# Expert products, gelus and output pieces dealt anew over 16 layers, one low half moved forward, and unused wide products in the stages after the experts

### What does this kernel compute?

```python
x = x + attention_conv(_ln_c(x), ...)                  # ahead of the part looked at
t = t + moe(_ln_t(t), Wg, W1, b1, W2, b2)              # 8 experts, hidden 512, scores of the top 2, exact gelu
x = x + grouped_3x3_conv(_ln_c(x), kernel, bias)
t = t + rk4(_ln_t(t), W1, b1, W2, b2, W3, b3)

# moe: every expert works on every token
for e in range(E):
    h = gelu(xt @ W1[e] + b1[e])
    out = out + (h @ W2[e] + b2[e]) * scores[:, e:e + 1]

# rk4: starts from token 0 of each image; 255 steps, one after another
def _mlp(y): h = tanh(y @ W1.T + b1); h = tanh(h @ W2.T + b2); return h @ W3.T + b3
def _rk4_step(y): k1 = f(y); k2 = f(y + dt/2*k1); k3 = f(y + dt/2*k2); k4 = f(y + dt*k3)
                  return y + dt * (k1 + 2*k2 + 2*k3 + k4) / 6
```

### What was edited?

The 24 expert products are dealt in another pattern over the 16 slots, with one now in slot 0. The last four gelus go one slot later, the four output pieces one slot later. The convolution's 27 products are spread more evenly over their 12 slots. In `layer` one product with a low weight half moves ahead of the wait for the low half of the tanh, and one with a high weight half moves behind the first group's end; the number of products is the same, 24 ahead of the first signal to VectorE and 8 behind it. `keep_clock` adds a product of 512 columns into a bank that nobody reads then: in slots 4 to 10 and 15 of the statistics, in slots 0 to 3 of the convolution, and in every slot of the output steps and the plain steps.

```diff
-PER_SLOT = (0, 2, 2, 2, 1, 2, 2, 1, 2, 2, 2, 1, 1, 1, 2, 1)
+PER_SLOT = (1, 2, 2, 1, 1, 1, 2, 2, 2, 1, 2, 1, 1, 1, 2, 2)
...
-ACT_ORDER = {1: (0, False), 2: (0, True), 3: (1, False), 4: (1, True), 5: (2, False), 6: (2, True), 7: (3, False),
-             8: (3, True)}
-BIAS_SLOT, ACC_SLOT, PIECES, SCALE_SLOT = 12, SLOTS, 4, SLOTS + 7
+ACT_ORDER = {1: (0, False), 2: (0, True), 3: (1, False), 4: (1, True), 6: (2, False), 7: (2, True), 8: (3, False),
+             9: (3, True)}
+BIAS_SLOT, ACC_SLOT, PIECES, SCALE_SLOT = 12, SLOTS + 1, 4, SLOTS + 7
...
-CONV_PER_SLOT = (1, 1, 3, 4, 3, 4, 2, 1, 1, 1, 3, 3)
+CONV_PER_SLOT = (2, 2, 3, 3, 2, 2, 3, 2, 2, 2, 2, 2)
...
                 low((0, 1), range(MC))
                 pe.wait_ge(rk_hi, count(s, j, lay, 1))
                 low((2, 3), (0, 1))
+                low((2,), (2,))
                 late()
                 pe.wait_ge(rk_lo, count(s, j, lay, 0))
-                high((0, 1), range(MC), False)
+                high((0, 1), (0, 1, 2), False)
+                high((0,), (3,), False)
                 pe.wait_ge(rk_lo, count(s, j, lay, 1))
                 high((2, 3), (0, 1), True).then_inc(rk_p, 1)
-                low((2, 3), (2, 3))
+                high((1,), (3,), False)
+                low((3,), (2,))
+                low((2, 3), (3,))
                 high((2, 3), (2, 3), True).then_inc(rk_p, 1)
...
+            def keep_clock():
+                mm(PS[7][:, :], CKH[:, 0:128], CKL[:, 0:TILE], start=True, stop=True)
+
             def statistics(t, slot):
+                if 4 <= slot < 11 or slot == SLOTS - 1:
+                    keep_clock()
...
             def conv(t, slot):
+                if slot < CONV_START:
+                    keep_clock()
...
             def give(i, slot):
+                keep_clock()
...
             with pe.Fori(S_PLAIN, STEPS) as s:
-                step(s, False)
+                step(s, False, lambda slot: keep_clock())
```

### What does the profiler show before the change?

One profiled execution on the slowest core, in us unless ns is written; L12 is line 12 of the kernel. 1 busy time (PEld: TensorE's weight loads), 2 busy tenths in 40 slices (PEclk: granted clock), 3 DMA queues, 4 the chain that ended last, 5 costly groups with the idle time before them and its releaser, 6 DMA issues.

```text
span 3100.8 us, 197320 instructions
## 1 busy us (share of the span) xinstructions
PE 2857.4 (92%) x77206; PEld 2373.3 (77%) x77206; DVE 2362.2 (76%) x12645; ACT 1432.8 (46%) x8958; POOL 514.4 (17%) x641
## 2 busy tenths in 40 slices
PE   7689999999999999999999998999999999999998
PEld 3367777777777777777778887888888787787787
DVE  4757777777777777777777777777777777777777
ACT  5355555555555555555554334334333333333333
POOL 5112232232222322322221000000100000000000
PEclk8679999999999999999998667888755555555555
DMA  3000000000000000000000000000000000000000
GB/s 110 0 11 11 10 14 10 10 14 10 14 10 10 14 10 10 14 10 14 10 10 9 0 0 1 0 0 0 4 11 0 0 0 0 0 0 0 0 0 14
DMA packets 21975, 28.13 MB, mean 9 GB/s; under 512 B 4384, under 2 KB 12896, under 8 KB 21544
## 3 DMA queue, kind: packets, MB, share of 16 engines
q1 hardware_dynamic: 21928, 27.48, 2.9%
HBM read 25.24 MB, written 2.23 MB: 9 GB/s over the span
## 4 chain that ended last, share of the span: by engine, by line
PE 79%; DVE 9%; ACT 7%; issue 4%; ACTq 0%; DMA 0%; DVEq 0%; SPq 0%; POOLq 0%; POOL 0%
PE PSUM L598 30%; PE PSUM L604 25%; PE PSUM L648 10%; DVE PSUM L1186 6%; PE PSUM L589 6%; ACT HA L900 3%; ACT HB L900 2%; PE PSUM L622 2%; PE PSUM L678 2%; PE PSUM L664 1%; PE PSUM L436 1%; PE PSUM L656 1%; PE PSUM L430 0%; PE PSUM L468 0%; DVE HA L1199 0%
## 5 line engine op out<-in xcount | busy, mean ns | idle before, releaser
L1186 DVE TENSOR_REDUCE PSUM<-PSUM 128x32 f32<-128x64 f32 x4080 | 887.4, 232 | 304.8 <-PE PSUM L604 236.1
L598 PE MATMUL PSUM<-HA,RL 128*128 128x16 f16 x16320 | 734.1, 172 | 124.6 <-ACT HA L900 104.3
L598 PEld LDWEIGHTS PSUM<-HA,RL 128*128 128x128 f16 x16320 | 574.5, 100 | 347.2 <-ACT HA L900 340.0
L901 ACT ACTIVATE PSUM<-PSUM 128x32 f32<-128x32 f32 x4080 | 788.2, 195 | 0.0
L598 PE MATMUL PSUM<-HB,RLU 128*128 128x16 f16 x16320 | 732.3, 172 | 46.5 <-ACT HB L900 23.1
L900 ACT ACTIVATE HB<-PSUM 128x32 f16<-128x32 f32 x2040 | 403.1, 198 | 742.8 <-DVE PSUM L1186 742.8
L900 ACT ACTIVATE HA<-PSUM 128x32 f16<-128x32 f32 x2040 | 402.4, 198 | 735.9 <-DVE PSUM L1186 735.8
L604 PE MATMUL PSUM<-HA,RH 128*128 128x32 f16 x16320 | 688.6, 181 | 0.0
L604 PE MATMUL PSUM<-HB,RHU 128*128 128x32 f16 x16320 | 687.9, 181 | 0.0
L598 PEld LDWEIGHTS PSUM<-HB,RLU 128*128 128x128 f16 x16320 | 572.0, 100 | 132.9 <-ACT HB L900 118.0
L604 PEld LDWEIGHTS PSUM<-HB,RHU 128*128 128x128 f16 x16320 | 572.9, 99 | 0.0
(11 more groups left out here) (220 smaller groups left out, 2802.2 us busy)
## 6 DMA issues: line engine op xcount, KB each, us to landing
G<-scores SPq DMA_DIRECT2D x64, 256.0 KB, 3.1
N<-in_x SPq DMA_DIRECT2D x8, 256.0 KB, 4.6
NHL<-in_w SPq DMA_DIRECT2D x1, 2048.0 KB, 10.1
STF<-in_w SPq DMA_DIRECT2D x1, 2048.0 KB, 14.4
out<-W2HL SPq DMA_DIRECT2D x8, 256.0 KB, 2.4
G<-in_r SPq DMA_DIRECT2D x1, 1024.0 KB, 5.2
R1K<-in_r SPq DMA_DIRECT2D x1, 256.0 KB, 2.7
R3F<-in_r SPq DMA_DIRECT2D x1, 256.0 KB, 5.4
```

Of the source, the lines that this page charges most:

```text
L598: mm(out[m // 2][:, 2 * B * (m % 2):2 * B * (m % 2) + B], lo[:, k, m], src[:, k, 0], start=False, stop=False)
L901: A(full, src, ACT.Tanh, scale=1.0 / scale).then_inc(rk_f, 1)
L1186: v.tensor_reduce(bank[:, SUM:SUM + 2 * B].rearrange("p (m b) -> p m b", m=2), bank[:, 0:4 * B].rearrange("p (m c b) -> p m b c", m=2, c=2 ...
```

### How fast was the old version?

| what | value |
|---|---|
| median of the runs | 3102.48 us |
| the profiled execution's own time | 3102.6 us |
| its span in the profile | 3100.8 us |
| PE busy | 2857.4 us (92%) |
| DVE busy | 2362.2 us (76%) |
| ACT busy | 1432.8 us (46%) |
| POOL busy | 514.4 us (17%) |

### Faster or slower?

Run time went down by 4.4%.

| | before | after |
|---|---|---|
| median of the runs | 3102.36 us (4 runs) | 2967.55 us (4 runs, 2962.96 to 2968.43) |
| ratio after / before | | 0.9557, 95% interval 0.9546 to 0.9569 |
| profiled execution's own time and span | 3102.6 us, 3100.8 us | 2962.96 us, 2961.1 us |
| mean granted clock of the profiled execution | 0.799 | 0.978 |

What follows compares the result with a forecast made beforehand. The prediction took the chain of 2040 recurrence layers to bound the kernel throughout. Savings of 88 us (expert rounds), 15 (low product), 29 (plain steps) and 8 (statistics, convolution) sum to 140 us, giving 2962 us, range 2925 to 3020.

Steps and rivals of the forecast that it cites:

- The chain of layers sets the end: Whole kernel: the chain of 2040 recurrence layers sets the end, so the gain is time saved per layer times the layers.
- The waiting gelu: Expert rounds, slot 1: dealing products 0 to 2 by slot 1 removes the first gelu's wait, 0.92 us a round.
- The pairs of products in slots 3 and 5: Expert rounds: pairs of products leave slots 3 and 5, which also carry state products, saving 0.2 us a round together.
- The output piece leaving slot 0: Expert rounds: the output piece leaves slot 0, where VectorE has most to do, saving an estimated 0.25 us a round.
- The low product ahead of the wait: Inside every layer: the low product fills a gap of perhaps 0.01 us, some 15 us over all layers at full clock.
- The plain steps: Some 78 plain steps: unused products hold full clock, a step falls from 11.14 to 10.76 us, 29 us in all.
- Statistics and convolution: Stages behind the experts: one unused product a slot should hold the clock, saving another 8 us in both together.
- The slower way: Later stages: clock stays at half, unused products overfill gaps by about 0.2 us, adding 180 us over some 900 layers; chance 0.05.

### Why was the prediction right in sum and wrong in three terms?

The measured 134.8 us have two main causes of nearly the same size. A slot is one layer of the recurrence, and 16 of them are a round. One expert product was dealt a slot too late: with it alone moved forward, the kernel before took 3039.6 instead of 3101.9 us, 62 us. And TensorE ran at half clock in much of the time behind the experts: with the unused products alone taken out of the changed kernel it took 3023.9 instead of 2967.6 us, 56 us. Most of the remaining 16 us are the pairs of products that left slots 3 and 5 (14.7 us by the trace).

**The chain of layers sets the end.** Right. The stages' sums of tanh-to-tanh times differ by 141 us, the spans of the two profiled executions by 140.

**The waiting gelu, forecast 0.92 us a round.** Right, and the measured mean is 0.97 us. ScalarE's next instruction at the end of slot 1 was a gelu whose last product TensorE reached only in slot 2; ScalarE idled 1.20 us, and the tanh of the recurrence stood behind the gelu. The Trainium skill, "TensorE: Matmul & The Clock Gate", in the section "Architectural detail: the array is 16× 32×32, not 1× 128×128", calls ScalarE and VectorE strict FIFO. By that rule a tanh can't pass a waiting gelu, and the trace agrees: the gelu started at 1006.81 us and the tanh behind it at 1007.39, and in all 512 gelus tanh and gelu kept the program's order.

**The pairs of products in slots 3 and 5, forecast 0.2 us a round together.** Right: 0.12 and 0.11 us, 14.7 us in 63 rounds. They stayed at 1.45 us when only the one product was moved, and went to 1.34 us with the new dealing. A gelu also left slot 5; it is not what cost, as slot 3 kept its gelu and fell by as much, and slot 4 of the kernel before, with a gelu, one product and a state product, took 1.339 us. No run moved the pairs alone.

**The output piece leaving slot 0, forecast 0.25 us a round.** Wrong: 0.05 us in this trace, and 0.002 to 0.03 us in three others with the same dealing of the experts' work; this is the step that made the expert rounds' sum 13 to 16 us too large. The step saw what left the slot and not what came in. The product newly in slot 0 starts late behind the loop's turn and holds the layer at 1.55 us; with slot 0 empty and the piece in slot 1 that layer took 1.337 us. So the piece did cost 0.26 us, and the product costs 0.21 to 0.26 us in its place. With both in the slot it took 1.60 us: the two costs overlap.

**The low product ahead of the wait, forecast 0.01 us a layer, 15 us.** Wrong: with the old order in place of the new one the kernel took 2965.8 us against 2967.6. Both orders take 0.81 us for the 32 weight loads; the gap of perhaps 0.01 us that I put between the last low and the first high product is no time that the recurrence gets back.

**The plain steps, forecast 29 us.** Right in mechanism and size, 29.8 us, but with some luck: the kernel has 73 plain steps where I took 78, and each gave 0.41 us where I took 0.38. The clock rose from 0.50 to 1.00 and the step fell from 11.14 to 10.74 us. The Trainium skill, same page, section "What's actually happening", has the clock go between 1.2 and 2.4 GHz by how busy TensorE has been. The two levels agree with the 0.50 and 1.00 granted here.

**Statistics and convolution, forecast 8 us together.** Wrong in size: 29.4 us. The step took the price of half clock from the plain layer, 0.05 us, where nothing but the small products stands in the gap. In the statistics the gap holds fp32 products of 128 columns, and each shows as two matmul records. In slots 11 to 13 of the kernel before the clock was 0.50, the two records of a slot took 0.77 us together, and the layers took 1.80, 1.68 and 1.79 us. In the changed kernel the clock was 1.00, the two took 0.47 us, and all three layers 1.34 us. TensorE in slot 11, before and after:

```profile
1768.49 0.77 PE L664 MATMUL PSUM<-SQ,ONES 128*128 128x128 f32 x2
```

```profile
1682.78 0.47 PE L673 MATMUL PSUM<-SQ,ONES 128*128 128x128 f32 x2
```

In the convolution, slots 6 and 7 with three and four products took 1.58 and 1.63 us, and 1.34 and 1.39 us with the same products once the unused ones stood ahead of them.

**The slower way, 180 us from unused products at half clock.** It did not come: the granted clock was 0.9 or more in every slice behind the experts. But the changed kernel shows what such a product costs at half clock. When the convolution began, the clock was 0.50 for 6.8 us, and three unused products fell into that time:

```profile
1782.54 0.59 PE L659 MATMUL PSUM<-CKL,CKH 128*128 128x512 f16 x1
1784.11 0.61 PE L659 MATMUL PSUM<-CKL,CKH 128*128 128x512 f16 x1
1785.53 0.59 PE L659 MATMUL PSUM<-CKL,CKH 128*128 128x512 f16 x1
```

The median of all 744 is 0.38 us. The three layers from tanh to tanh behind them took 1.49, 1.39 and 1.56 us, against 1.38 us for a plain layer at half clock without such a product. That is 0.10 us more in the mean, half of the 0.2 that the 180 us were reckoned from; with it I estimate 90 us over 900 layers, which is less than the 103 us saved elsewhere. Three layers are few for such a figure.

That the sum came out is in part luck, as the misses cancel: 13 us too much for the piece and 15 for the low product, against 21 too little for statistics and convolution and some 5 too little for the gelu and the pairs.

### What carries over to other kernels?

When work is dealt into the gaps of a recurrence, check for each in-order engine that what its filler waits for is issued by its producer in the same slot or an earlier one; a gelu one slot ahead of its product cost 0.97 us in every round, more than all crowded slots together. The price of a half clock is to be read in the fullest gap and not in the emptiest: it was 0.05 us in a plain layer and 0.24 to 0.47 us where the gap was full. If a chain of short products lets TensorE's clock fall, one wide unused product in each gap can be free (1.337 us a layer with it) and pay.

### What did the runs show of the hardware?

- TensorE can show as busy and be granted half the clock. In the plain steps of before it showed as busy for 273.0 of 300 us and was granted 0.50; its products there had 16 to 64 columns. With one unused product of 512 columns a layer it was busy for 293.5 of 300 us and was granted 1.00.
- The clock mattered little to the short products here. The weight loads of two plain layers, before at clock 0.50, where the 32 loads from 2852.33 to the next line's 2853.18 take 0.85 us:

```profile
2852.33 0.40 PEld L598 LDWEIGHTS PSUM<-HA,RL 128*128 128x128 f16 x12 [0.23 <-ACT HA L900]
2852.65 0.40 PEld L604 LDWEIGHTS PSUM<-HA,RH 128*128 128x128 f16 x12
2852.97 0.18 PEld L598 LDWEIGHTS PSUM<-HA,RL 128*128 128x128 f16 x4
2853.07 0.18 PEld L604 LDWEIGHTS PSUM<-HA,RH 128*128 128x128 f16 x4
2853.18 0.18 PEld L622 LDWEIGHTS PSUM<-HSS,RH 128*128 128x128 f16 x4
```

  At clock 1.00 they took 0.81 us: 26.6 against 25.3 ns a product, for twice the clock.
- The product in slot 0 costs its 0.21 us only behind a turn of the loop. In the first of the loop's 63 passes, entered from above, the layer of slot 0 took 1.34 us with the same product in it; the median of the 63 was 1.55. What TensorE does in the 0.23 us of issue (fetching behind the jump, or working out the weights' address) was not told apart.
